# A causal attention in a one-core block: another order of its eight tasks, and its row maxima handed over earlier

## The chip, the cores and the metric

The kernel runs on one core of a Trainium2 chip. The metric is device time in microseconds (us) for one launch that computes the whole reference: 1184.41 us, the median of three runs (1183.71 to 1185.71).

## The reference, cut to what matters

Four residual layers on 1024 tokens of width 256, in float32:

```
x = x + attention_a(layernorm(x))   # 16 heads of 128, RMS-normed q and k, full softmax
x = x + ffn(layernorm(x))           # 16 experts, the best 2 of each token, and a shared one
x = x + attention_b(layernorm(x))   # 16 heads of 16, rotary, causal
x = x + ffn(layernorm(x))
```

The change is in `attention_b`. For each head h, with q, k and v of 1024 tokens by 16:

```
s = q k^T, with s[t, u] = -inf for u > t
o = softmax(s) v / 16
```

The softmax takes the maximum of each row from its scores before the exponential.

## The kernel before

**Tasks.** `attention_b` (one function; its engines' programs are the functions inside it) cuts the work into eight tasks (g, c): a group g of four heads (two pairs, 2g and 2g + 1) and a half c of the 512 query tokens. A task with c = 0 sees four blocks of 128 keys ("short": 6 key units, 6 maximum units), one with c = 1 eight ("long": 14 and 14). `TASKS` gives their order: (0,0), the four long ones, then (1,0), (2,0), (3,0). In all there are 80 key units and 80 maximum units, numbered in the order of the tasks.

**Two passes.** A maximum unit (`max_scores` on TensorE, L1913 and for the mask L1920; `max_of` on VectorE, L1821) computes scores with queries on the partitions, and VectorE takes the negated row maximum. For a long task a last small operation (L1828) joins the maxima of both key halves. When all units of a task are done, its maxima go into the operand `qst` as two more rows for each head: GpSimd splits them into a high and a low part (`split_max`, L1704 and L1706), TensorE turns them (`fold`, L1969) into the bank `mix_ps`, ScalarE copies them out (`fold_out`, L1778), and GpSimd issues four DMAs into `qst` (`fold_in`, L1733). TensorE's first key unit of the task waits until these have landed (`folded[k]`). A key unit (`scores_t`, L1935) then computes the scores with keys on the partitions, already less the maximum; ScalarE takes the exponential (`exp_of`, L1788), GpSimd zeroes what the mask forbids (`cut`, L1713), and TensorE multiplies by the values (`times_v`, L1954). At a task's end ScalarE copies the product (`out_t`), TensorE turns it back (`back`, L1979, again in `mix_ps`), and VectorE divides by the sums (`finish`).

**Order.** Scores of both kinds share three PSUM slots in turn. Each engine runs a fixed program: a prologue (projections of q, k and v; maximum units 0 to 11, with `fold` of task 0 behind unit 7 and a value projection behind every second unit), then steps 0 to 79. Step s has key unit s, then the maximum units from `lead[s]` to `lead[s + 1]`, then what the plan places there: the value product of two steps back, a fold, a back-transposition. `lead` keeps the maxima at least six units ahead of the task whose keys run, spread evenly over that task's steps; where the next task is long and the present one short it takes two or three a step. Here tasks 0 and 1 are (0,0) and (0,1): steps 0 to 5 are the keys of (0,0) and carry units 12 to 25 (the rest of (0,1), and six of (1,1)); step 6 begins (0,1), step 20 (1,1), step 34 (2,1), step 48 (3,1), step 62 (1,0), step 68 (2,0), step 74 (3,0). Steps 62 to 67 carry one unit of (3,0) each. The split, the fold and the row moves of a task stand in three successive steps: for (0,1) in 4, 5 and 6. Within a step GpSimd runs its cut first, then row moves, then a split.

**Inputs.** Each pair of heads lies in `qst` and `kst`, which DMAs gather from the projection (`row_move`, L1656). Pairs 0 and 1 come first, from three queues, in halves; pairs 2 to 7 follow from SyncE alone in order, twelve moves each (`pair`), counted on `pair_in[p]`. At the first maximum unit of a task TensorE waits for its pairs:

```
if k < 5 and i == END[k] - len(max_units(TASKS[k][1])):
    for pair in range(2):
        if k < 2:
            pe.wait_ge((early_in, pair_in)[k][pair], 16 * 8)
            pe.wait_ge(first_lows_in[k][pair], 16 * 4)
        else:
            pe.wait_ge(pair_in[2 * TASKS[k][0] + pair], 16 * 12)
```

Of the kernel before, what the change touches and what calls it, by code (L numbers as in the profile page):

```python
# [1497 lines left out]
def attention_b(nc, scope, m, w, b_values, w_proj, b_proj, o_sb, wp_hi, wp_lo):  # L1498
# [16 lines left out]
    with ExitStack() as inner:  # L1515
# [21 lines left out]
        mix_ps = ak.ps("mix_ps", [P, C])  # L1537


        TASKS = [(0, 0), (0, 1), (1, 1), (2, 1), (3, 1), (1, 0), (2, 0), (3, 0)]  # L1540


        def max_units(c):
# [17 lines left out]
        NU = len(KEYS)  # L1561
        assert len(MAXES) == NU
        END = [max(i for i, u in enumerate(MAXES) if u[0] == k) + 1 for k in range(8)]
        START = [min(s for s, u in enumerate(KEYS) if u[0] == k) for k in range(8)]
        AHEAD = 6


        lead = [0] * (NU + 1)
        for s in range(NU + 1):
            k = max(k for k in range(8) if START[k] <= s)  # L1570
            here = END[k] + AHEAD
            if k + 1 < 8 and END[k + 1] + AHEAD > here:
                here += (s - START[k]) * (END[k + 1] - END[k]) / (START[k + 1] - START[k])
            lead[s] = min(NU, int(here))
        FIRST = lead[0]

# [16 lines left out]
        last_batch = [max(n for n, b in enumerate(batches) if b[0] == k) for k in range(8)]  # L1593
        out_step = {batches[last_batch[k]][2] + LAG: k for k in range(8)}
        back_step = {batches[last_batch[k]][2] + LAG + 3: k for k in range(8)}
        fold_step = {}
        for k in range(1, 8):
            s = min((s for s in range(NU) if lead[s + 1] >= min(NU, END[k] + 2)), default=NU)
            while s in fold_step:
                s += 1  # L1600
            fold_step[s] = k
            assert s < START[k], (k, s)
        STEPS = NU + LAG + 4


# [32 lines left out]
        pair_in = [ak.sem(f"pair_in{i}") for i in range(HB // 2)]  # L1638
# [20 lines left out]
        with nc.Block() as block:  # L1659
# [31 lines left out]
            @block.gpsimd  # L1691
            def _(pool):
                nc.gpsimd.memset(two_ones[:, :], 1.0).then_inc(ones_set, 1)
                nc.gpsimd.memset(v_ext[:, :, DB:HB * VS:VS], 1.0)
                nc.gpsimd.memset(v_ext[:, :, HB * VS:HB * VS + VW - VS], 0.0).then_inc(v_set, 1)

                def split_max(k):

                    top = neg[:, k, 0].rearrange("p t i r -> p t (i r)")
                    if TASKS[k][1]:  # L1700
                        pool.wait_ge(least, sum(c for _, c in TASKS[0:k + 1]))
                    else:
                        pool.wait_ge(max_out, END[k])
                    nc.gpsimd.tensor_copy(parts[:, k, :, :, 0], top).then_inc(high, 1)  # L1704
                    pool.wait_ge(high, k + 1)
                    nc.gpsimd.tensor_tensor(parts[:, k, :, :, 1], top, f32(parts[:, k, :, :, 0]), ALU.subtract)\  # L1706
                        .then_inc(parts_set, 1)

                def cut(s):

                    pool.wait_ge(st_exp, s + 1)
                    where = heads_of(s, slice(0, P)).rearrange("p r i w -> p (i r) w")
                    nc.gpsimd.affine_select(out=where, in_=where, compare_op=ALU.is_ge, fill=0.0, base=0,  # L1713
                                            pattern=[[0, where.shape[1]], [1, P]], channel_multiplier=-1)\
                        .then_inc(st_cut, 1)

                def first_lows(half, landed):
                    cols = slice(half * C, (half + 1) * C)
                    pool.wait_ge(qk_lo_out, 2 * half + 1)
                    for p in range(2):  # L1720
                        for r in range(2):
                            row_move(pool, p, r, qst, 1, q_lo[0], cols, landed[p])
                    pool.wait_ge(qk_lo_out, 2 * half + 2)
                    for p in range(2):
                        for r in range(2):
                            row_move(pool, p, r, kst, 2, k_lo[0], cols, landed[p])

                def fold_in(k):
                    g, c = TASKS[k]
                    pool.wait_ge(parts_out, k + 1)  # L1730
                    for i in range(GH):
                        r = i % 2
                        pool.dma_start(f32(qst[64 * r + KM:64 * r + KS, 2 * g + i // 2, c * C:(c + 1) * C]),  # L1733
                                       rows_m[k % 2][2 * i:2 * i + 2, :]).then_inc(folded[k], 16)

                for half in range(2):
                    first_lows(half, first_lows_in[half])
                split_max(0)
                fold_in(0)
                for s in range(NU):  # L1740
                    if masked_key(s):
                        cut(s)
                    if s - 2 in fold_step:
                        fold_in(fold_step[s - 2])
                    if s in fold_step:
                        split_max(fold_step[s])
                    if s == NU // 2:
                        pool.wait_ge(wp_hi_set, 1)
                        nc.gpsimd.tensor_tensor(wp_lo[:, :, :], wp_raw[:, :, :], f32(wp_hi[:, :, :]), ALU.subtract)\
                            .then_inc(wp_lo_set, 1)  # L1750
                        nc.gpsimd.tensor_tensor(m.x[:, :, :], m.x[:, :, :],
                                                out_bias[:, :].unsqueeze(1).broadcast_to([P, NT, E]), ALU.add)\
                            .then_inc(biased, 1)

            @block.scalar
            def _(act):
# [39 lines left out]
                for s in range(STEPS):  # L1796
                    if s < NU:
                        exp_of(s)
                    if s == NU // 4:
                        act.wait_ge(wp_in, 32)  # L1800
                        nc.scalar.activation(wp_hi[:, :, :], wp_raw[:, :, :], ACT.Copy).then_inc(wp_hi_set, 1)
                    if s - 1 in fold_step:
                        fold_out(fold_step[s - 1])
                    if s in out_step:
                        out_t(out_step[s])

# [60 lines left out]
            def _(pe):  # L1867
# [27 lines left out]

                def max_scores(i):
                    k, t, pairs, c0, c1 = MAXES[i]
                    width = c1 - c0
                    if k < 5 and i == END[k] - len(max_units(TASKS[k][1])):
                        for pair in range(2):  # L1900
                            if k < 2:
                                pe.wait_ge((early_in, pair_in)[k][pair], 16 * 8)
                                pe.wait_ge(first_lows_in[k][pair], 16 * 4)
                            else:
                                pe.wait_ge(pair_in[2 * TASKS[k][0] + pair], 16 * 12)
                    slot_free(("max", i))
                    for j, pair in enumerate(pairs):
                        p = 2 * TASKS[k][0] + pair
                        out = [slot[slot_of["max", i]][:, r, j * width:(j + 1) * width] for r in range(2)]
                        masked = c1 > t * P  # L1910
                        for r in range(2):
                            rows = slice(64 * r, 64 * r + KM)
                            last = nc.tensor.matmul(out[r], qst[rows, p, t * P:(t + 1) * P], kst[rows, p, c0:c1],  # L1913
                                                    start=True, stop=not masked)
                        if masked:

                            for eye, mask, end in ((m.ident_bf, m.mask, False), (m.ident_sh, m.mask_sh, True)):
                                for r in range(2):
                                    rows = slice(64 * r, 64 * r + 64)
                                    last = nc.tensor.matmul(out[r][:, width - P:width], eye[rows, :], mask[rows, :],  # L1920
                                                            start=False, stop=end)
                    last.then_inc(max_mm, 1)
# [71 lines left out]
                for s in range(STEPS):  # L1994
                    if s < NU:
                        scores_t(s)
                        for i in beside(s):
                            max_scores(i)
                    if s in pv_step:
                        times_v(*pv_step[s])  # L2000
                    if s - 1 in fold_step:
                        fold(fold_step[s - 1], outs)
                        folds += 1
                    if s in back_step:
                        back(back_step[s], folds)
                        outs += 1
# [365 lines left out]
```

## Time and profile before

| | |
|---|---|
| median of 3 runs | 1184.41 us |
| the profiled execution | 1183.25 us, its span 1181.5 us |
| busy in the span | TensorE 92%, VectorE 70%, ScalarE 54%, GpSimd 33% |
| mean granted TensorE clock | 0.954 of full speed |
| second attention | about 862.9 to 1027 us of the span |

Times in the rows are microseconds from the start of the span, if not marked ns. PE is TensorE's matmuls, PEld its weight loads, DVE VectorE, ACT ScalarE, POOL GpSimd, SP SyncE; a name with q behind it is an engine's instruction queue, which issues DMAs. L1913 is line 1913 of the kernel. In a timeline, successive instructions of one form on one engine are merged into one row with their count. "Idle before" is the time in which the engine did nothing, with what ended it; "issue" means that no releaser shows. The clock is a share: 1.00 is 2.4 GHz, 0.50 is 1.2 GHz.

### The profile page before, as it was taken

The numbers are of one execution on the slowest core, as the hardware profiler recorded it, in microseconds if no ns is written. First come the engines' busy times: TensorE is split into PE (matmuls) and PEld (weight loads), VectorE is DVE, ScalarE is ACT, GpSimd is POOL, SyncE is SP. The second block draws the span as 40 slices with busy tenths as digits, with TensorE's granted clock in tenths as the row PEclk, the third lists the DMA queues.
The fourth block names the chain that finished last, engine by engine and source line by source line (L and its number), as shares of the span: only waits on it lengthen the run. The fifth ranks groups of instructions, "written<-read, shape, count | busy, mean of one in ns | idle before, by whom it ended". The sixth has DMA issues, their size and how long they took to land. (4 is left out here: it accounts for less than half of the span.)

```text
span 1181.5 us, 23055 instructions
## 1 busy us (share of the span) xinstructions
PE 1081.3 (92%) x7552; PEld 895.3 (76%) x7552; DVE 829.7 (70%) x1871; ACT 642.1 (54%) x1196; POOL 388.6 (33%) x418
## 2 busy tenths in 40 slices
PE   4799999999999999999999997899677889778995
PEld 4699999999999999999999997745463334378553
DVE  5578778778777877877887876577548675255772
ACT  2466556556656656655565654456222567634661
POOL 3434224323413413422331403463232133515231
PEclk9899999999999999999999997999887899969998
DMA  7910000000000000000000003822335300082224
GB/s 209 182 36 14 2 14 15 0 13 13 13 0 13 13 0 13 13 0 13 0 0 1 1 1 147 272 82 90 98 78 101 61 3 3 17 279 90 82 89 134
DMA packets 39636, 65.19 MB, mean 55 GB/s; under 512 B 7254, under 2 KB 30646, under 8 KB 38422
## 3 DMA queue, kind: packets, MB, share of 16 engines
q1 hardware_dynamic: 31510, 50.60, 16.3%
q0 software_dynamic: 5376, 11.17, 2.9%
q10 hardware_dynamic: 2688, 2.62, 0.7%
q8 instruction: 35, 0.57, 0.2%
q14 instruction: 27, 0.22, 0.1%
HBM read 39.95 MB, written 17.87 MB: 49 GB/s over the span
## 5 line engine op out<-in xcount | busy, mean ns | idle before, releaser
L553 ACT ACTIVATE a_pt_hi<-a_t_ps 128x512 fp32r<-128x512 f32 x256 | 139.4, 596 | 107.7 <-PE a_t_ps L779 107.3
L638 DVE TENSOR_REDUCE a_neg_max<-a_s_ps 128x1 f32<-128x1024 f32 x128 | 156.1, 1219 | 37.5 <-PE a_s_ps L272 37.2
L646 DVE TENSOR_TENSOR a_pt_lo<-a_t_ps,a_pt_hi 128x512 fp32r<-128x512 f32 x256 | 164.1, 682 | 8.0 <-ACT a_pt_hi L553 1.0
L441 POOL TENSOR_TENSOR a_rrms<-a_msq,a_minus_half 128x8 f32<-128x8 f32 x32 | 52.5, 1640 | 333.9 <-DVE a_msq L622 333.9
L615 DVE CUSTOM_DVE_ANT_0 a_junk<-a_qkv 128x128 f32<-128x128 f32 x256 | 99.1, 387 | 79.6 <-ACT a_qkv L517 73.6
L270 PE MATMUL a_pv_ps<-a_pt_hi,a_v_hi 128*128 128x256 f32 x512 | 154.4, 302 | 0.0
L541 ACT ACTIVATE a_probs<-a_s_ps,a_neg_max 128x1024 f32<-128x1024 f32 x128 | 143.6, 1122 | 4.1 <-DVE a_neg_max L638 4.1
L517 ACT ACTIVATE a_qkv<-a_mm_ps 128x384 f32<-128x384 f32 x124 | 61.0, 492 | 154.4 <-PE a_mm_ps L272 154.4
L272 PE MATMUL a_pv_ps<-a_pt_hi,a_v_lo 128*128 128x256 f32 x512 | 144.3, 282 | 0.0
L271 PE MATMUL a_pv_ps<-a_pt_lo,a_v_hi 128*128 128x256 f32 x512 | 144.0, 281 | 0.0
L779 PE MATMUL a_t_ps<-m_ident,a_probs 128*128 128x128 f32 x1024 | 132.9, 272 | 0.1
L779 PEld LDWEIGHTS a_t_ps<-m_ident,a_probs 128*128 128x128 f32 x1024 | 117.0, 141 | 3.9 <-issue 1.1
L1821 DVE TENSOR_REDUCE ba_neg<-ba_slot 128x2 f32<-128x1024 f32 (+2 forms) x80 | 87.8, 1114 | 38.3 <-PE ba_slot L1920 25.0
L270 PE MATMUL a_s_ps<-a_qk_hi 128*128 128x512 f32 x256 | 104.1, 407 | 1.6 <-DVE a_qk_lo L630 1.6
L271 PE MATMUL a_s_ps<-a_qk_lo,a_qk_hi 128*128 128x512 f32 x256 | 101.2, 395 | 0.0
L272 PE MATMUL a_s_ps<-a_qk_hi,a_qk_lo 128*128 128x512 f32 x256 | 101.0, 394 | 0.0
L271 PEld LDWEIGHTS a_pv_ps<-a_pt_lo,a_v_hi 128*128 128x128 f32 x512 | 97.3, 190 | 0.0
L270 PEld LDWEIGHTS a_pv_ps<-a_pt_hi,a_v_hi 128*128 128x128 f32 x512 | 97.1, 190 | 0.0
L272 PEld LDWEIGHTS a_pv_ps<-a_pt_hi,a_v_lo 128*128 128x128 f32 x512 | 96.9, 189 | 0.0
L270 PE MATMUL a_mm_ps<-a_w_hi,m_xnt_hi 128*128 128x384 f32 x248 | 84.7, 341 | 2.3 <-PEq L102 1.7
L272 PE MATMUL a_mm_ps<-a_w_hi,m_xnt_lo 128*128 128x384 f32 x248 | 84.0, 339 | 0.0
L271 PE MATMUL a_mm_ps<-a_w_lo,m_xnt_hi 128*128 128x384 f32 x248 | 83.8, 338 | 0.0
(314 smaller groups left out, 2451.0 us busy)
## 6 DMA issues: line engine op xcount, KB each, us to landing
moe_w_sb<-in_w SPq DMA_DIRECT2D x8, 1408.0 KB, 11.4
sorted_rows_moe<-m_xnt SPq DMA_DIRECT2D x8, 771.0 KB
moe_xg<-sorted_rows_moe SPq DMA_DIRECT2D x48, 128.5 KB, 2.1
a_w_raw<-in_w_qkv SPq DMA_DIRECT2D x16, 384.0 KB, 3.1
moe_w_sb<-in_w2a SPq DMA_DIRECT2D x2, 2048.0 KB, 22.7
a_wo_raw<-in_w_o SPq DMA_DIRECT2D x1, 2048.0 KB
m_rows<-results SPq DMA_DIRECT2D x8, 256.0 KB, 5.3
moe_rows<-results ACTq DMA_DIRECT2D x8, 256.0 KB, 6.0
```

Source lines behind the costliest of these rows:

```text
L270: nc.tensor.matmul(out, w_hi, x_hi, start=start, stop=False, **kw)
L271: nc.tensor.matmul(out, w_hi, x_lo, start=False, stop=False, **kw)
L272: return nc.tensor.matmul(out, w_lo, x_hi, start=False, stop=stop, **kw)
L441: nc.gpsimd.tensor_tensor(rrms[:, tiles, :].rearrange("p t c -> p (t c)"), msq[:, tiles, :].rearrange("p t c -> p (t c)"), minus_half[:, : ...
L517: nc.scalar.activation(qkv[:, i, :], bank_of(p, i)[:, 0:C3], ACT.Copy).then_inc(qkv_out, 1)
L541: nc.scalar.activation(probs[q][:, :], s_ps[q][:, :], ACT.Exp, bias=neg_max[:, q:q + 1], accum_out=sums[c][:, t:t + 1]).then_inc(s_exp, 1)
L553: nc.scalar.activation(pt_hi[J % 2][:, 4 * a:4 * a + 4, (t % 2) * P:(t % 2 + 1) * P], t_ps[a][:, :, :], ACT.Copy).then_inc(p_hi_out, 1)
L615: last = nc.vector.tensor_tensor_reduce(out=junk[:, :], in0=qk, in1=qk, scale=1.0, scalar=0.0, op0=ALU.mult, op1=ALU.add, accum_out=ssq[:, ...
L638: nc.vector.tensor_reduce(neg_max[:, q:q + 1], s_ps[q][:, :], AX.X, ALU.max, negate=True).then_inc(s_max, 1)
L646: nc.vector.tensor_tensor(pt_lo[t // 2 % 2][where], t_ps[a][:, :, :], f32(pt_hi[t // 2 % 2][where]), ALU.subtract).then_inc(p_lo_out, 1)
L779: last = nc.tensor.transpose(t_ps[a][:, k, :], probs[t % 2][:, kb * P:(kb + 1) * P], m.ident[:, :])
L1821: nc.vector.tensor_reduce(neg[:, k, c0 // C, t % HALF, pairs[0]:pairs[-1] + 1, :].rearrange("p i r -> p r i"), slot[slot_of["max", i]][:, ...
```

## The change

The order of the tasks becomes (0,0), (1,0), the four long ones, (2,0), (3,0). So the maximum units 6 to 11 of the prologue are those of (1,0); steps 0 to 5 (keys of (0,0)) carry one unit of (0,1) each, 12 to 17; steps 6 to 11 (keys of (1,0)) carry units 18 to 31; step 12 begins (0,1), and steps 12 to 67 are the four long tasks; (2,0) and (3,0) are steps 68 to 79, as before. `SUDDEN` is the first long task, now number 2. For it alone the split stands in the step in which its last unit stands (9), the fold in step 10 and the row moves in step 10 too; for the other tasks the three follow one another as before (for (1,0): steps 1, 2 and 3). The waits for pairs go by group and half instead of by the task's number, and the last tasks have them too.

```diff
-        TASKS = [(0, 0), (0, 1), (1, 1), (2, 1), (3, 1), (1, 0), (2, 0), (3, 0)]
+        TASKS = [(0, 0), (1, 0), (0, 1), (1, 1), (2, 1), (3, 1), (2, 0), (3, 0)]
...
+        SUDDEN = min(k for k in range(1, 8) if TASKS[k][1] > TASKS[k - 1][1])
...
             if k + 1 < 8 and END[k + 1] + AHEAD > here:
                 here += (s - START[k]) * (END[k + 1] - END[k]) / (START[k + 1] - START[k])
+            if s >= START[SUDDEN]:
+                here = max(here, END[SUDDEN] + AHEAD + 0)
             lead[s] = min(NU, int(here))
...
-        fold_step = {}
+        split_step, fold_step, rows_step = {}, {}, {}
         for k in range(1, 8):
-            s = min((s for s in range(NU) if lead[s + 1] >= min(NU, END[k] + 2)), default=NU)
-            while s in fold_step:
+            margin = 0 if k == SUDDEN else 2
+            s = min((s for s in range(NU) if lead[s + 1] >= min(NU, END[k] + margin)), default=NU)
+            while s in split_step:
                 s += 1
-            fold_step[s] = k
+            split_step[s] = k
+            fold_step[s + 1] = k
+            rows_step[s + 1 if k == SUDDEN else s + 2] = k
...
@@ gpsimd
-                    if s - 2 in fold_step:
-                        fold_in(fold_step[s - 2])
-                    if s in fold_step:
-                        split_max(fold_step[s])
+                    if s in rows_step:
+                        fold_in(rows_step[s])
+                    if s in split_step:
+                        split_max(split_step[s])
@@ scalar; on tensor likewise fold(...)
-                    if s - 1 in fold_step:
-                        fold_out(fold_step[s - 1])
+                    if s in fold_step:
+                        fold_out(fold_step[s])
@@ tensor, max_scores
-                    if k < 5 and i == END[k] - len(max_units(TASKS[k][1])):
+                    if i == END[k] - len(max_units(c)):
                         for pair in range(2):
-                            if k < 2:
-                                pe.wait_ge((early_in, pair_in)[k][pair], 16 * 8)
-                                pe.wait_ge(first_lows_in[k][pair], 16 * 4)
+                            if g == 0:
+                                pe.wait_ge((early_in, pair_in)[c][pair], 16 * 8)
+                                pe.wait_ge(first_lows_in[c][pair], 16 * 4)
                             else:
-                                pe.wait_ge(pair_in[2 * TASKS[k][0] + pair], 16 * 12)
+                                pe.wait_ge(pair_in[2 * g + pair], 16 * 12)
```

## Rows read from the trace of the kernel before

**Rows 1.** Stretches of the second attention: busy us of each engine, its instructions, granted clock.
```profile
core 0: us, PE busy (x) PEld busy (x) DVE busy (x) ACT busy (x) POOL busy (x), PEclk, DMA share, GB/s
...
886.30:894.20 7.90, 5.34 (x35) 3.61 (x34) 7.90 (x10) 1.87 (x2) 2.46 (x6) 1.00 0.64 108
894.20:899.80 5.60, 3.58 (x41) 2.21 (x40) 5.28 (x7) 2.58 (x3) 0.82 (x2) 1.00 0.57 100
899.80:913.40 13.60, 12.28 (x60) 4.98 (x60) 11.69 (x12) 2.71 (x4) 2.46 (x6) 0.50 0.57 97
913.40:918.20 4.80, 0.02 (x2) 0.05 (x2) 0.00 (x0) 0.59 (x1) 2.02 (x4) 0.86 0.65 109
918.20:927.10 8.90, 8.90 (x60) 3.93 (x60) 4.36 (x4) 4.70 (x5) 0.00 (x0) 0.50 0.58 101
927.10:942.60 15.50, 13.24 (x112) 5.54 (x109) 12.27 (x13) 9.48 (x11) 5.09 (x12) 1.00 0.19 39
942.60:964.30 21.70, 18.84 (x170) 8.17 (x170) 16.73 (x18) 14.26 (x17) 5.24 (x13) 1.00 0.01 3
...
1002.20:1011.80 9.60, 8.94 (x110) 4.71 (x106) 6.69 (x9) 6.38 (x9) 6.21 (x14) 1.00 0.01 2
```

**Rows 2.** Timeline of VectorE: start us, length, line, operation, count [idle before <- releaser].
```profile
895.78 2.94 DVE L1821 TENSOR_REDUCE ba_neg<-ba_slot 128x2 f32<-128x1024 f32 x3
...
904.63 0.17 DVE L1828 TENSOR_TENSOR ba_neg<-ba_neg 128x16 f32<-128x16 f32 x1
...
907.37 5.75 DVE L1821 TENSOR_REDUCE ba_neg<-ba_slot 128x2 f32<-128x1024 f32 x5 [1.44 <-PE ba_slot L1913]
```

**Rows 3.** Timeline of TensorE at step 68.
```profile
1011.77 0.49 PE L1935 MATMUL ba_slot<-ba_qst,ba_kst 50*128 50x512 f32 x2 [0.30 <-issue]
```

**Rows 4.** Timeline of TensorE, prologue: units 0 and 1, unit 6, fold, step 0.
```profile
880.53 0.33 PE L1913 MATMUL ba_slot<-ba_kst,ba_qst 48*128 48x128 f32 x2 [1.95 <-DVE m_rows L1813]
...
881.76 0.39 PE L270 MATMUL ba_pv_ps<-wb_hi,m_xnt_hi 128*128 128x256 f32 x1
...
886.32 0.84 PE L1913 MATMUL ba_slot<-ba_kst,ba_qst 48*128 48x512 f32 x4
888.37 0.60 PE L1969 MATMUL ba_mix_ps<-m_ident,ba_parts 128*8 128x128 f32 x4 [1.20 <-POOL ba_parts L1706]
...
894.22 0.50 PE L1935 MATMUL ba_slot<-ba_qst,ba_kst 50*128 50x512 f32 x2
```

**Rows 5.** Timeline of SyncE's DMA issues: pair 2's first, pair 3's first and last.
```profile
880.01 0.59 SPq L1656 DMA_DIRECT2D ba_qst<-ba_highs  x1
...
888.41 0.60 SPq L1656 DMA_DIRECT2D ba_qst<-ba_highs  x1
...
895.40 0.59 SPq L1656 DMA_DIRECT2D ba_kst<-m_xnt  x1
```

**Rows 6.** Tile ba_kst, 895.3 to 895.9: landing of pair 3's last move.
```profile
DMA to landing us min/median/max: 2.3/2.3/2.3
```

**Rows 7.** Timeline of GpSimd: row moves of task 0.
```profile
889.88 2.05 POOL L1733 DMA_DIRECT2D ba_qst<-ba_rows_m  x4 [1.57 <-ACT ba_rows_m L1778]
```

**Rows 8.** Tile ba_qst, 891.3 to 891.6: landing of these row moves.
```profile
DMA to landing us min/median/max: 2.0/2.1/2.1
```

**Rows 9.** Timeline of all engines around the start of task (0,1).
```profile
908.62 0.20 POOL L1704 CAST ba_parts<-ba_neg 128x16 fp32r<-128x16 f32 x1
...
912.37 1.02 PE L1969 MATMUL ba_mix_ps<-m_ident,ba_parts 128*8 128x128 f32 x4
...
913.42 0.59 ACT L1778 ACTIVATE ba_rows_m<-ba_mix_ps 8x512 f32<-8x512 f32 x1 [4.08 <-PE ba_mix_ps L1969]
...
914.30 2.02 POOL L1733 DMA_DIRECT2D ba_qst<-ba_rows_m  x4 [4.25 <-ACT ba_rows_m L1778]
...
918.18 0.80 PE L1935 MATMUL ba_slot<-ba_qst,ba_kst 50*128 50x512 f32 x2 [4.79 <-issue]
...
919.33 1.08 PE L1954 MATMUL ba_pv_ps<-ba_highs,ba_v_ext 128*32 128x256 f32 x8
...
921.49 0.65 PE L1954 MATMUL ba_pv_ps<-m_xnt,ba_v_ext 128*32 128x128 f32 x8
```

More of the change, by code:

```diff
@@ L1595, in attention_b @@
         back_step = {batches[last_batch[k]][2] + LAG + 3: k for k in range(8)}
-        fold_step = {}
+        split_step, fold_step, rows_step = {}, {}, {}
         for k in range(1, 8):
-            s = min((s for s in range(NU) if lead[s + 1] >= min(NU, END[k] + 2)), default=NU)
-            while s in fold_step:
+            margin = 0 if k == SUDDEN else 2
+            s = min((s for s in range(NU) if lead[s + 1] >= min(NU, END[k] + margin)), default=NU)
+            while s in split_step:
                 s += 1
-            fold_step[s] = k
+            split_step[s] = k
+            fold_step[s + 1] = k
+            rows_step[s + 1 if k == SUDDEN else s + 2] = k
             assert s < START[k], (k, s)
+        assert len(fold_step) == len(rows_step) == 7
         STEPS = NU + LAG + 4
@@ L1897, in max_scores @@
                     k, t, pairs, c0, c1 = MAXES[i]
-                    width = c1 - c0
-                    if k < 5 and i == END[k] - len(max_units(TASKS[k][1])):
+                    width, c = c1 - c0, TASKS[k][1]
+                    g = TASKS[k][0]
+                    if i == END[k] - len(max_units(c)):
                         for pair in range(2):
-                            if k < 2:
-                                pe.wait_ge((early_in, pair_in)[k][pair], 16 * 8)
-                                pe.wait_ge(first_lows_in[k][pair], 16 * 4)
+                            if g == 0:
+                                pe.wait_ge((early_in, pair_in)[c][pair], 16 * 8)
+                                pe.wait_ge(first_lows_in[c][pair], 16 * 4)
                             else:
-                                pe.wait_ge(pair_in[2 * TASKS[k][0] + pair], 16 * 12)
+                                pe.wait_ge(pair_in[2 * g + pair], 16 * 12)
                     slot_free(("max", i))
@@ L2000, in _ @@
                         times_v(*pv_step[s])
-                    if s - 1 in fold_step:
-                        fold(fold_step[s - 1], outs)
+                    if s in fold_step:
+                        fold(fold_step[s], outs)
                         folds += 1
```

## The prediction

> **What bounds the kernel now.** The table of stretches comes first, cut at the seams of the second attention [rows 1]. From 927.1 on (to 964.3 in the rows) TensorE is busy 85 and 87% of a stretch and bounds it; VectorE and ScalarE follow. Before that nothing bounds for long: 886.3 to 913.4 is paced by VectorE's maxima (in 886.3 to 894.2 it is busy throughout; 14 maximum units of steps 0 to 5 run from 895.78 to 913.12, 17.34 us [rows 2]), and from 913.4 to 918.2 almost nothing runs. The reader is to see three things in that table: the hole of 4.80 us, two stretches at a granted clock of 0.50 (1.2 GHz instead of 2.4), and in the first of them a TensorE that is nevertheless busy 12.28 of 13.60 us. Then the timelines: TensorE's to see at which instruction it stands (it works strictly in program order), SyncE's to see when inputs of later heads arrive.
>
> I walk through the change along the path: start of step 0, steps 0 to 5, steps 6 to 11, then the rest, and compare where step 68 starts (1011.77 before [rows 3]). From there to the end both programs are the same: tasks (2,0) and (3,0), the projection, the expert layer.
>
> **1. The prologue: a wait that comes forward (+12.3 us).** Maximum units 6 to 11 run ahead of step 0. Before, they belong to task (0,1), whose heads were landed; now they belong to task (1,0), heads pairs 2 and 3, and unit 6 carries the waits for all twelve moves of pair_in[2] and of pair_in[3]. In the trace TensorE is at unit 6 at 886.32 [rows 4]. SyncE issues its moves one after the other, about 0.63 us apart: pair 2 from 880.01, pair 3 from 888.41, pair 3's last at 895.40 [rows 5], and that one lands 2.3 us after its issue [rows 6]: 897.7. Its queue doesn't depend on TensorE, and nothing in the diff touches its order. So TensorE stands from 886.3 to 897.7: 11.4 us. Behind it are queued the fold of task 0 (before at 888.37 [rows 4]), three value projections, units 6 to 11 and step 0; VectorE (after units 4 and 5), ScalarE (rows_m, first exponential) and GpSimd (rows, first cut) all wait for that. Before, the first unit of heads 2 and 3 was number 20, in step 3, past that landing: the moves were wholly hidden.
>
> From unit 6 to step 0 takes 7.90 us now (886.32 to 894.22 [rows 4]). Afterwards it is bounded below by the fold's chain: two narrow units of 128 and 256 columns (1.23 us, 880.53 to 881.76 [rows 4]), then from the fold's start at 888.37 to the landing of the last of four row moves: GpSimd 889.88 + 2.05, the last issued 0.51 before that end, landed 2.1 later [rows 7, 8], 893.5, so 5.1 us. Start of step 0 at 897.7 + 1.2 + 5.1 = 904.0. Above: TensorE's 5.34 us of work in 886.3 to 894.2 [rows 1] at half the clock with no overlap, 10.7: 908.4. The half clock is likely, since after the 4.8 us hole the clock was 0.50 for the following 8.9 us [rows 1], and this hole is more than twice as long; part of the work waits for VectorE at either clock, and four of the six units are narrower. I take 906.5: +12.3 (bounds +9.8 and +14.2).
>
> **2. Steps 0 to 5 (+0.7 us).** The best likeness are the six short steps with one maximum unit each that stand before step 68 now and vanish from there: 9.60 us, TensorE busy 8.94 [rows 1]. The new steps have four value products and a back-transposition fewer, but a chain of their own: task 1's split in step 1, fold in step 2, rows in step 3, all needed at step 6. Below: VectorE's six units at 1.2 us and that chain, about 8.5; above, TensorE at 1.2 GHz: (8.94 less 3.2 for what is gone) times two, 11.5. I take 10.3, as the clock is still low at the start. So +0.7 (bounds -1.1, +1.9).
>
> **3. Steps 6 to 11, and the hole (-3.7 us).** They carry the same 14 maximum units in the same order as steps 0 to 5 before, which with the hole took 23.96 (894.22 to 918.18 [rows 4, 9]). Now the split of task (0,1) comes a step earlier. Before, its minimum is done at 904.63 + 0.17 [rows 2] but the split starts at 908.62 [rows 9], behind step 4's cut on GpSimd. From the fold at 912.37 to step 6's first scores it is then 5.8 us (transposition, ScalarE at 913.42, GpSimd's four moves from 914.30 [rows 9]), with nothing of TensorE left beside it. Now the fold ends step 10, and step 11 lies beside the chain: three reductions at 1.15 us (5.75 for five [rows 2]) and a value product of 0.85 at 2.4 GHz to 1.51, in all 4.3 to 4.9. So 0.9 to 1.5 us of hole remain. GpSimd's rows now stand ahead of step 11's cut (2.0 us of issuing), which is needed only for the product in step 13: no cost. Added are two value products of task 0 (1.08 and 0.65 at 1.2 GHz, which stood after the hole [rows 9]), and in step 10 a back-transposition that must wait for ScalarE's copy of the fold (0.6 us) as both use mix_ps. Below: VectorE's 17.34 plus 1.0 = 18.3. Above, TensorE at 1.2 GHz throughout: 12.28 + 2 x 3.58 [rows 1] + 1.7 + 2.0 = 23.1. I take 20.3: -3.7 (bounds -5.7, -0.9).
>
> **4. Steps 12 to 67 (-2.0 us).** They are the former steps 6 to 61, unit for unit. Of these the first task takes 24.4 us (8.90 at half clock + 15.50), the next, at full clock, 21.7 for the same work [rows 1]: 2.7 us are the clock's. A shorter hole, after a stretch in which TensorE is dense, should keep most of that: -2.0 (bounds -2.7, 0). The waits that change for tasks 5 to 7 are for moves landed long before: nothing.
>
> **Sum.** 12.3 + 0.7 - 3.7 - 2.0 = +7.3 us. The profiled execution took 1183.25 us (span 1181.5 and 1.75 around it): 1190.6 on its own scale. It lies 1.16 below the median 1184.41; the forecast on that scale is 1191.7. All terms at their low ends give 9.8 - 1.1 - 5.7 - 2.7 = +0.3, at their high ends 14.2 + 1.9 - 0.9 = +15.2.
>
> **A rule against a row.** TensorE fell to half clock at 899.8 with no hole before it: in the 5.6 us before it was busy 3.58 us, in short gaps [rows 1]. The Trainium skill (TensorE: Matmul & The Clock Gate, Part 1: The HAM clock gate) gives 1.2 GHz as the state of an idle engine, which activity releases. By that rule the clock would rise once work resumes after 897.7 and hold through steps 0 to 11; by the row it may fall again in steps 0 to 5, which are about as thin.
>
> **Rivals.**
> a) The clock holds at 2.4 GHz from step 0 on (the rule above): step 0 at 906.5, steps 0 to 5 in 9.4, 6 to 11 in 18.6, 12 to 67 less 2.7: 12.3 - 0.2 - 5.4 - 2.7 = +4.0, 1188.4. For it: TensorE's load there fits VectorE's pace. Against: the fall at 899.8.
> b) The clock stays at 0.50 until about step 20: 14.2 + 1.9 - 2.0 + 0 = about +13, 1197 or so. For it: the long hole; against: dense work at half clock raised it by 927.1 [rows 1].
> c) The stall is absorbed: VectorE, which sets the pace to step 12, never runs dry after 897.7. All low ends, +0.3 to +2: 1185.5. It decides at step 12: where its scores start by 930.5 (918.18 + 9.60 + 2.7), nothing is lost.
> d) Faster: unit 6 does not stand, because pair 3 is in by 886.3. Then term 1 is about -1 (narrower units) and the others -0.2, -5, -2.7: -9, 1175.5. It needs twenty-four moves within 6 us of 880.01, 0.26 apart instead of 0.63; only another order on SyncE would do it, or a landing I ascribe to the wrong pair. Its price decides from a landing before about 889.
>
> **How the numbers follow.** The forecast 0.57, a 0.19, b 0.12, c 0.08, d 0.04. A change under 0.2% (2.4 us) can't be told from none here. Faster: d, 0.04; same: most of c and a corner of a, 0.08; slower: 0.88. The range runs from 1186.5 (between c and a) to 1197 (b): the terms' own uncertainties lie within.
>
> **What would show it.** In the changed profile: TensorE idle from about 886 to 898 ahead of unit 6, its end at pair 3's landing; the fold of task 0 near 899 instead of 888.37; step 0 at 904 to 908; a clock of 0.50 in that stretch; no hole of 4.8 us ahead of task (0,1)'s scores, at most 2; step 12 near 937; task (0,1) in 22 us rather than 24.4. Wrong would be: TensorE passing unit 6 near 886, step 12 before 931, or a step 68 within 2 us of 1011.8.

## The result and the profile after

The kernel got slower: a median of 1192.99 us of 9 runs (1190.5 to 1199.7) against 1183.32 us of 9 runs of the kernel before on the same chip (1179.55 to 1186.19); ratio 1.0089 with an interval of 1.0069 to 1.0108, about 10.5 us (the medians lie 9.7 apart). The forecast was 1191.7 in a range of 1186.5 to 1197. The profiled execution took 1191.85 us, its span is 1190.1.

First the table of stretches of the changed kernel, which answers to [rows 1]. Columns: stretch and length, busy us and instructions of each engine, granted clock, DMA share, GB/s.

```profile
863.80:879.60 15.80, 14.52 (x60) 11.71 (x60) 5.24 (x8) 5.17 (x8) 9.09 (x19) 0.89 0.46 99
879.60:888.80 9.20, 9.15 (x66) 6.90 (x66) 7.80 (x11) 0.00 (x0) 0.00 (x0) 0.58 0.56 107
888.80:898.00 9.20, 0.00 (x1) 0.00 (x0) 0.47 (x2) 0.00 (x0) 0.42 (x2) 0.50 0.60 102
898.00:908.90 10.90, 10.84 (x70) 8.21 (x70) 6.81 (x8) 1.87 (x2) 2.06 (x4) 0.50 0.72 102
908.90:920.60 11.70, 10.96 (x49) 4.47 (x48) 7.81 (x8) 5.66 (x7) 5.21 (x12) 0.50 0.54 97
920.60:935.70 15.10, 14.85 (x102) 7.42 (x98) 10.80 (x11) 5.29 (x6) 2.42 (x7) 0.50 0.44 87
935.70:940.00 4.30, 3.01 (x26) 1.33 (x24) 3.95 (x6) 1.18 (x2) 2.95 (x6) 1.00 0.03 4
940.00:961.60 21.60, 19.15 (x168) 8.05 (x168) 17.53 (x19) 14.42 (x17) 4.63 (x12) 1.00 0.01 2
```

The third line is the new hole: 9.2 us in which every engine is idle but for scraps, while DMA goes on at 102 GB/s. The old hole (913.4 to 918.2 in [rows 1]) has no line here. The clock column stands at 0.50 for four lines on end.

TensorE's timeline of the changed kernel: unit 0, the last value projection ahead of the hole, unit 6, the fold of task 0, step 0. It answers to [rows 4].

```profile
879.65 0.33 PE L1921 MATMUL ba_slot<-ba_kst,ba_qst 48*128 48x128 f32 x2 [1.33 <-DVE m_rows L1820]
...
888.39 0.41 PE L272 MATMUL ba_pv_ps<-wb_hi,m_xnt_lo 128*128 128x256 f32 x1
...
898.06 0.48 PE L1921 MATMUL ba_slot<-ba_kst,ba_qst 48*128 48x128 f32 x2 [9.26 <-issue]
...
900.28 1.01 PE L1977 MATMUL ba_mix_ps<-m_ident,ba_parts 128*8 128x128 f32 x4
...
908.92 0.79 PE L1943 MATMUL ba_slot<-ba_qst,ba_kst 50*128 50x512 f32 x2
```

Unit 6 stands for 9.26 us; the profile names "issue" and no releaser. What it waited for is found on SyncE: pair 3's first and last move (they answer to [rows 5]), and below, from the view of tile ba_kst, the landing of the last ([rows 6]).

```profile
888.66 0.63 SPq L1663 DMA_DIRECT2D ba_qst<-ba_highs  x1
...
895.66 0.59 SPq L1663 DMA_DIRECT2D ba_kst<-m_xnt  x1
```
```profile
DMA to landing us min/median/max: 2.3/2.3/2.3
```

895.66 + 2.3 = 897.96, and unit 6 starts at 898.06. All engines around the start of task (0,1), now step 12, answer to [rows 2, 9]:

```profile
931.92 0.18 DVE L1835 TENSOR_TENSOR ba_neg<-ba_neg 128x16 f32<-128x16 f32 x1
932.16 0.20 POOL L1711 CAST ba_parts<-ba_neg 128x16 fp32r<-128x16 f32 x1 [1.30 <-DVE ba_neg L1835]
...
934.98 0.93 PE L1977 MATMUL ba_mix_ps<-m_ident,ba_parts 128*8 128x128 f32 x4
...
935.94 0.59 ACT L1785 ACTIVATE ba_rows_m<-ba_mix_ps 8x512 f32<-8x512 f32 x1 [0.68 <-PE ba_mix_ps L1977]
...
936.82 2.02 POOL L1740 DMA_DIRECT2D ba_qst<-ba_rows_m  x4 [0.85 <-ACT ba_rows_m L1785]
...
939.99 0.51 PE L1943 MATMUL ba_slot<-ba_qst,ba_kst 50*128 50x512 f32 x2 [0.34 <-issue]
```

The split follows the minimum at once (before it lay 3.8 us behind it), and 0.34 us are left of a hole of 4.79. So the diff did on the fold what it was meant to do, and lost more ahead of it. Step 68, the common point behind the change, starts at 1021.71 against 1011.77 [rows 3], 9.9 us late; from there to the end the same program ran 1.3 us shorter.

### The profile page after: what moved, and what is told of

It is laid out like the page before. It is cut to its first block and busy times, and to the rows that moved or that the text cites. A ratio compares the mean times of both kernels' runs of the same rounds, so it can differ in the third digit from the quotient of the medians.

```text
span 1190.1 us, 23058 instructions
## 1 busy us (share of the span) xinstructions
PE 1088.5 (91%) x7552; PEld 899.7 (76%) x7552; DVE 831.1 (70%) x1871; ACT 642.0 (54%) x1196; POOL 388.7 (33%) x418
## 5 line engine op out<-in xcount | busy, mean ns | idle before, releaser
L270 PE MATMUL a_mm_ps<-a_w_hi,m_xnt_hi 128*128 128x384 f32 x248 | 84.9, 342 | 2.3 <-PEq L102 1.7
## 6 DMA issues: line engine op xcount, KB each, us to landing
moe_w_sb<-in_w SPq DMA_DIRECT2D x8, 1408.0 KB, 11.4
```

What stands on the lines that cost most here:

```text
L270: nc.tensor.matmul(out, w_hi, x_hi, start=start, stop=False, **kw)
```

## The experiments

All ratios are to the kernel before, on the same chip, with 95% intervals; "us" worked out from a ratio is its excess times 1184.

**Does the stall carry the loss, and what is the fold's timing worth?** Four kernels. e1 spreads pairs 2 and 3 over three queues, so that pair 3 is in sooner; e2 makes it later by one pair; e3 and e4 each make one half of the change alone.

```diff
 e1  SyncE:
-                for p in range(2, HB // 2):
-                    pair(p)
+                pair(sp, 2, (0,))
+                for p in range(4, HB // 2):
+                    pair(sp, p)
     GpSimd: + pair(pool, 3)      ScalarE: + pair(act, 2, (1,))
```


> The changed kernel, with pairs 2 and 3 fetched from three queues: the first half of pair 2 from SyncE, its second half from ScalarE, all of pair 3 from GpSimd, each behind that queue's earlier moves. Nothing else differs. Theory W (the wait of unit 6 for pair 3, and the low clock behind it, is the whole loss): both pairs are in by 885 to 889, TensorE passes unit 6 without the 9.3 us of idleness, step 0 starts near 894 to 896, and the time falls by 13 to 16 us against the changed kernel, to about 1178, which is 4 to 7 us under the kernel before. Rival O (the new order itself costs: value products and back-transpositions now stand in the dense steps 6 to 11): the stall goes, but steps 0 to 11 stay at 31 us and more; about 1183 to 1186, not faster than before. Rival Q (the stall only hides the queues): moving the stall's end moves nothing, about 1193.


```diff
 e2  SyncE:
-                for p in range(2, HB // 2):
+                for p in (2, 4, 3, 5, 6, 7):
```


> The changed kernel, with SyncE's pairs in the order 2, 4, 3, 5, 6, 7, so that pair 3 lands twelve moves (7.6 us at 0.63 each) later. W: unit 6 stands until about 905.5 and the time rises by 7.0 to 8.0 us against the changed kernel, one for one, since the clock is at 0.50 in either. O and Q: part of it disappears in slack later on, 0 to 4 us.


```diff
 e3
-        TASKS = [(0, 0), (1, 0), (0, 1), (1, 1), (2, 1), (3, 1), (2, 0), (3, 0)]
+        TASKS = [(0, 0), (0, 1), (1, 1), (2, 1), (3, 1), (1, 0), (2, 0), (3, 0)]
```


> Only the second part of the change: the old order of tasks, with the split of the first long task's maxima in step 3 instead of 4, the fold and the row moves in step 4 instead of 5 and 6. W says that this part is a gain: the 4.8 us hole ahead of step 6 shrinks to about 1 to 2, which is worth 2.5 to 4 us against the kernel before, some 1180. O says that the hole is ended by step 5's VectorE work anyway: within 1 us of the kernel before.


```diff
 e4
-            if s >= START[SUDDEN]:
-                here = max(here, END[SUDDEN] + AHEAD + 0)
-            margin = 0 if k == SUDDEN else 2
+            margin = 2
-            rows_step[s + 1 if k == SUDDEN else s + 2] = k
+            rows_step[s + 2] = k
```


> Only the first part of the change: the new order of tasks, with split, fold and row moves of the first long task in steps 10, 11 and 12 instead of 9, 10 and 10. W: the stall at unit 6 as in the changed kernel, and a hole of about 5 us ahead of step 12 instead of 0.3; 3 to 5 us over the changed kernel, about 1197. O: as the changed kernel within 1 us.

Measured: e1 1.0061 (1.0036 to 1.0087), e2 1.0154 (1.0126 to 1.0183), e3 0.9964 (0.9946 to 0.9981), e4 1.0107 (1.0081 to 1.0133). TensorE at unit 6 in the timelines of e2 and of e1:

```profile
904.06 0.48 PE L1921 MATMUL ba_slot<-ba_kst,ba_qst 48*128 48x128 f32 x2 [19.90 <-issue]
```
```profile
892.86 0.48 PE L1925 MATMUL ba_slot<-ba_kst,ba_qst 48*128 48x128 f32 x2 [2.52 <-DMA ba_kst<-m_xnt]
```

In e2 pair 3's last move is issued 7.4 us later, counted from unit 0 (878.30 to 901.67, against 879.65 to 895.66); from unit 0 to unit 6 takes 25.76 us instead of 18.42, and the kernel is 7.7 us slower than the changed one: here a microsecond of landing was, within the intervals, a microsecond of the end. In e1 the idleness ahead of unit 6 falls from 9.26 to 2.52 us, and from unit 0 (881.58) to unit 6 takes 7.1 us less; yet the ratio is only 3.3 us better where 13 to 16 were expected, and its interval overlaps that of the changed kernel. That needed a test of its own (e5). e3 is faster than both kernels, by about 4.3 us than the kernel before, at a median of 1179.99. The reader sees why at the old hole, all engines in e3 from step 4's scores to the first scores of task (0,1):

```profile
904.03 0.79 PE L1943 MATMUL ba_slot<-ba_qst,ba_kst 50*128 50x256 f32 x4
...
905.61 1.02 PE L1977 MATMUL ba_mix_ps<-m_ident,ba_parts 128*8 128x128 f32 x4
906.67 0.59 ACT L1785 ACTIVATE ba_rows_m<-ba_mix_ps 8x512 f32<-8x512 f32 x1 [0.77 <-PE ba_mix_ps L1977]
907.54 2.02 POOL L1740 DMA_DIRECT2D ba_qst<-ba_rows_m  x4 [0.94 <-ACT ba_rows_m L1785]
...
912.43 0.79 PE L1943 MATMUL ba_slot<-ba_qst,ba_kst 50*128 50x512 f32 x2 [2.06 <-issue]
```

2.06 us are left of the 4.79 of [rows 9], and steps 0 to 5 with the hole took 20.57 us instead of 23.96. What the timing is worth in the new order is not shown: e4 lacks it, and in its profile the hole ahead of task (0,1) is back; but it is only 2.1 us slower than the changed kernel (expected 3 to 5), with overlapping intervals.

```profile
940.52 0.79 PE L1941 MATMUL ba_slot<-ba_qst,ba_kst 50*128 50x512 f32 x2 [4.09 <-issue]
```

**What the remedies cost themselves, and the wait without the order.** e5 puts e1's feeding into the kernel before, where no wait needs it; e7 moves pairs 2 and 3 up in the changed kernel on two queues, ahead of the second halves of pairs 0 and 1; e8 leaves the stall and puts 24 products of 512 columns, whose results nobody reads, ahead of unit 6's waits; e9 is the kernel before with only the wait.

```diff
 e5 (to the kernel before)  as e1
 e7  SyncE:
+                pair(sp, 2)
...
-                for p in range(2, HB // 2):
-                    pair(p)
+                for p in range(4, HB // 2):
+                    pair(sp, p)
     ScalarE: + pair(act, 3)
 e8  TensorE, max_scores:
+                    if i == END[0]:
+                        slot_free(("max", i))
+                        for f in range(24):
+                            nc.tensor.matmul(slot[slot_of["max", i]][:, 0, :], w.hi[:, 0, 0:P], ...)
 e9 (to the kernel before)  TensorE, max_scores:
+                    if i == END[0]:
+                        for pair in (2, 3):
+                            pe.wait_ge(pair_in[pair], 16 * 12)
```


> The kernel before with the three-queue feed of the run with pairs 2 and 3 from SyncE, ScalarE and GpSimd. It doesn't need them earlier, so this prices the feed alone. If the feed itself costs (the three queues' moves slow the first moves that units 0 to 5 wait for), 1 to 4 us over the kernel before, and that much of the missing gain in the changed kernel with this feed is explained; if it is free, within 1 us.

> The changed kernel with pairs 2 and 3 served ahead of the second halves of pairs 0 and 1, which the new order needs only from unit 12 on: SyncE moves pair 2 right after the first keys, ScalarE moves pair 3 before the second half of the queries. No queue and no move is added. W: pairs 2 and 3 are in by 888, unit 6 stands no more than 1 us, step 0 starts at 894 to 898; with the gains of the fold and the seam the time is 1178 to 1184. O: at least 1187, since steps 0 to 11 keep their price.

> The changed kernel with 24 idle products of 512 columns on TensorE ahead of the waits of unit 6, into the slot that unit 6 overwrites: some 5.6 us of them at 2.4 GHz, 10.2 at 1.2. They fill the stall so that the clock can rise in it. Theory C (a third to a half of the loss is the low clock after the stall: 0.50 from 881 to 935.7 in the changed kernel's profile): the granted clock is 1.00 from about 895 on, unit 6 to step 0 takes 7 instead of 10.9 us, steps 0 to 5 under 10 instead of 11.7; 4 to 8 us under the changed kernel, about 1187. Rival: the clock falls again in the thin steps that follow, and the time stays within 2 us of the changed kernel.

> The kernel before with one thing added: TensorE waits at maximum unit 6 for all moves of pairs 2 and 3, as it does in the changed kernel, though the unit doesn't use them here. Order and folds stay the old ones. Theory W (the wait that came forward is the loss, and the rest of the change a gain of some 4 us): unit 6 stands until about 898 and the time is 10 to 14 us over the kernel before, 1194 to 1198, more than the changed kernel's loss. Rival O (the new order costs by itself): VectorE and the hole ahead of step 6 absorb a part, 3 to 8 us.

Measured: e5 1.0046 (1.0025 to 1.0066), e7 1.0038 (1.0016 to 1.0060), e8 1.0080 (1.0055 to 1.0106), e9 1.0116 (1.0092 to 1.0141). TensorE in e9, unit 6 and step 0:

```profile
897.41 1.22 PE L1916 MATMUL ba_slot<-ba_kst,ba_qst 48*128 48x512 f32 x4 [11.96 <-DMA ba_kst<-m_xnt]
...
905.28 0.50 PE L1938 MATMUL ba_slot<-ba_qst,ba_kst 50*128 50x512 f32 x2
```

e9 is the plainest witness. Its units 6 to 11 need neither of the two pairs, and the wait alone costs 13.7 us (10.9 to 16.7): the stall of 11.96, and little beside it (unit 6 to step 0 takes 7.87, before 7.90). e5 shows where e1's gain probably went: its feeding costs 5.4 us (3.0 to 7.8; expected 1 to 4) where it has nothing to win, and 3.3 + 5.4 = 8.7 is near the 7.1 by which units 0 to 6 became shorter, though each of the two prices is uncertain by 2 to 4 us. In e7 unit 6 does not stand at all:

```profile
890.92 0.48 PE L1924 MATMUL ba_slot<-ba_kst,ba_qst 48*128 48x128 f32 x2
```

It is 6.0 us faster than the changed kernel and still slower than the kernel before. That is what rival O had named (at least 1187), not the 1178 to 1184 of theory W; whether the order or the moved loads cost the rest is what e10 was made to tell. e8 is inconclusive. The table of its stretches from unit 0 on:

```profile
876.90:888.50 11.60, 11.50 (x90) 8.99 (x90) 8.15 (x13) 0.00 (x0) 0.42 (x2) 1.00 0.56 103
888.50:896.40 7.90, 0.00 (x0) 0.00 (x0) 0.00 (x0) 0.00 (x0) 0.00 (x0) 0.72 0.59 102
896.40:905.70 9.30, 8.82 (x72) 6.78 (x72) 6.17 (x8) 1.87 (x2) 2.04 (x4) 0.69 0.59 102
905.70:915.60 9.90, 8.30 (x48) 3.22 (x48) 7.55 (x8) 5.66 (x7) 5.18 (x12) 0.83 0.62 106
```

The products started at 882.68, ran at full clock and were over after 5.78 us, far from filling the stall; 7.99 us of idleness remained. So it did not try a stall without idleness. Steps 0 to 11 were 5.3 us shorter than in the changed kernel's profile, but steps 12 to 67 gave 3.6 of them back, and the ratio can't be told from 1.0089.

**The stall taken out of the changed kernel, and put into the fast one.** e10 lets units 6 to 11 read the pairs that are landed, and moves the wait to the first scores of task (1,0); it leaves out that task's own maxima (they are those of the first group of heads). e11 is e3 with e9's wait.

```diff
 e10
-                    if i == END[k] - len(max_units(c)):
+                    if k != 1 and i == END[k] - len(max_units(c)):
-                        p = 2 * TASKS[k][0] + pair
+                        p = 2 * TASKS[k][0] + pair if k != 1 else pair
...
     TensorE, main_scores, first scores of a task:
+                        if k == 1:
+                            for pair in (2, 3):
+                                pe.wait_ge(pair_in[pair], 16 * 12)
```


> The changed kernel without the stall and with the queues untouched: the maximum units of task (1,0) read pairs 0 and 1, which have landed, instead of pairs 2 and 3, and TensorE waits for pairs 2 and 3 only at the task's first key unit, step 6. So the maxima that task (1,0) takes off its scores are those of other heads; everything else is as in the changed kernel. W (the loss is the wait, and the order itself costs about 1 us): TensorE passes unit 6 at once, step 0 starts 11 to 14 us earlier, and the time is 1179 to 1183, at or below the kernel before. O (the order costs by itself what the run with the other order of moves kept, 4.5 us): 1187 to 1190.

> The old order of tasks with the new fold timing and with the added wait of unit 6 for pairs 2 and 3: all of the change but the order. W: the two parts add, -4.3 + 13.7 = +9.4 us against the kernel before, 1192 to 1195, as the changed kernel within 2 us. O: clearly below the changed kernel, by 4 us or more, which would be the order's own price.

Measured: e10 1.0004 (0.9976 to 1.0032), e11 1.0102 (1.0073 to 1.0131). TensorE in e10, unit 6 and step 0:

```profile
882.15 0.33 PE L1921 MATMUL ba_slot<-ba_kst,ba_qst 48*128 48x128 f32 x2
...
889.98 0.50 PE L1946 MATMUL ba_slot<-ba_qst,ba_kst 50*128 50x512 f32 x2 [0.23 <-DVE ba_neg L1828]
```

and in e11, unit 6:

```profile
895.30 1.22 PE L1924 MATMUL ba_slot<-ba_kst,ba_qst 48*128 48x512 f32 x4 [11.83 <-DMA ba_kst<-m_xnt]
```

The profiled execution of e10 took 1174.9 us, one of its fastest; its runs spread from 1172.92 to 1188.23. Without the stall the changed kernel is 10.1 us faster and level with the kernel before (1183.32 is what theory W named, at its edge, and not O's 1187 to 1190); with it the fast one loses all it had. The change is thus one wait at a price of 10 to 16 us (e10 -10.1, e9 +13.7, e11 against e3 +16.3) and one gain of about 4 (e3 -4.3); the sum of e9 and e3, +9.4, stands beside the measured 10.5 of the changed kernel and 12.1 of e11.

One thing stays open: whether the new order costs or saves anything apart from the wait. With the wait on both sides it is 1.5 us ahead (changed against e11), without it 4.7 behind (e10 against e3), with intervals of about 4 us around each: the first lies well inside its interval, the second just outside.

## Why the prediction was right, and where it was off

- **Term 1, the wait.** Its mechanism stood: unit 6 was predicted at 897.7 and came at 898.06, by the same queue, spacing and landing. The stall is 9.26 and not 11.4 us, because the clock fell at 881.07, ahead of it, so that units 0 to 5 took longer. What was mis-sized is "from unit 6 to step 0": I took 8.8 us between 6.3 and 10.7; it took 10.86, above the upper bound. That bound doubled the 5.34 us of the old stretch, whose units 6 to 11 belong to a long task and need no mask; the new ones belong to a short task, and each carries mask products (70 matmuls in the stretch instead of 35). At full clock, in e10, this stretch was busy 6.51 us (first line below). And it ran at half clock, busy 10.84 of 10.90 us. The prediction took that clock for a consequence of the hole; in the changed kernel it fell at 881.07, ahead of the hole, and e7, in which unit 6 does not stand, has it in the same stretch too (second line). Step 0 came at 908.92 instead of 906.5, 14.7 late instead of 12.3.

```profile
882.20:890.00 7.80, 6.51 (x73) 4.80 (x72) 7.72 (x11) 1.87 (x2) 2.47 (x6) 1.00 0.62 106
890.90:901.80 10.90, 10.88 (x72) 8.23 (x72) 7.25 (x9) 1.87 (x2) 2.46 (x6) 0.50 0.75 115
```

- **Term 2, steps 0 to 5.** Taken as 10.3 (8.5 to 11.5), measured 11.69, above its bound again: the whole stretch ran at 0.50, busy 10.96 of 11.70.
- **Term 3, steps 6 to 11 and the hole.** Taken as 20.3, measured 19.38, at half clock to 935.68; hole 0.34 instead of 0.9 to 1.5. A gain of 4.6 instead of 3.7.
- **Term 4, steps 12 to 67.** Taken as 2.0 less, measured 81.72 against 83.99, 2.3 less. That this gain is the change's is not shown: the same 56 steps took 84.9 to 88.3 us in the profiles of e1, e2, e4, e7, e8 and e10, all in the new order, and 85.0 to 88.2 in those of e3, e5, e9 and e11 in the old one. That the term fits one pair of profiles may be luck.
- **Sum.** 14.7 + 2.1 - 4.6 - 2.3 = +9.9 at step 68, forecast +7.3. The mis-sized terms are 1 and 2, by the low clock in both and the mask products in term 1. The time (1191.7 against 1192.99) is nearer than the change (+7.3 against 10.5), because the forecast started from 1184.41 and the kernel before measured 1183.32 beside the result.
- **The rivals.** a) is refuted in this execution: the clock stood at 0.50 from 881.07 to 935.68, 54.6 us, though TensorE was busy in 36.65 of the 37.7 us from 898.0 on. The Trainium skill (TensorE: Matmul & The Clock Gate, Part 1: The HAM clock gate) has activity release the throttle; here 37 us of it did not. b) came nearest in kind, with the rise just ahead of step 12 and not at step 20; its own terms add up to +14.1, or 1198.5, and not to the 13 and 1197 that stand there. c) is refuted by its own test, step 12 at 939.99 and not by 930.5, and by e2 and e9: nothing absorbed the stall. d) did not happen, and e7 shows that its condition, another order of loading, takes the stall away; e7 is still 0.38% behind the kernel before, and what makes that up was not separated.
- How far the low clock belongs to the change can't be settled from single profiles. In e2, e4, e8 and e9, with the stall too, the stretch from unit 6 to step 0 had 0.69 to 0.79 and took 7.9 to 9.2 us; yet e8, which differs by its added products alone, ended level with the changed kernel. e9's price, taken from timed runs, stays near the length of its stall.

## What to carry to other kernels

When an order of work is changed, look at the first instruction that reads each input, not only at the work itself: a wait that was hidden for fourteen units became the longest hole of the stage, at its full length. Take a change of two parts apart: here the fold's timing alone beats both kernels, and it was buried under the order's wait. Before a load is sped up to serve a new order, price the faster load in the old one, where it has nothing to win.

## What the runs showed of the hardware

In the changed kernel's profile a clock of 1.2 GHz held through the 37.7 us from 898.0 on, in which TensorE was busy 97%. It had fallen at 881.07, before the stall; 863.80 to 879.60 had been busy 14.52 of 15.80 us, with 1.33 us ahead of unit 0 as the longest gap. In the kernel before it stood at 0.86 on average over the hole from 913.4 to 918.2, in which TensorE was busy 0.02 us, and at 0.50 in the stretches on both sides [rows 1]: there it rose while nothing ran.

In e1, where row moves are issued from three queues at once, they landed later. The two lines are the view of tile ba_qst, moves issued from about 880 to 881.9, first in the kernel before (SyncE and ScalarE), then in e1 (GpSimd besides):

```profile
DMA to landing us min/median/max: 2.4/2.5/3.3
```
```profile
DMA to landing us min/median/max: 4.4/5.4/6.1
```

The Trainium skill (DMA: Bandwidth & Descriptors, Issuing engines are not separate DMA queues) says that transfers started by several engines share the same 16 DMA engines and interleave; these lines agree. It also calls the time of issuing usually small relative to the DMA itself. That holds here for one move, 0.63 us of SyncE against a landing of 2.3; but 24 in a row took about 16 us (880.01 to 896.0 in the kernel before), and the last of them ended the stall.
